# Attention over 256-token slices: PV with both key sides stationary together, and a new order of the step's work

### What does this kernel compute?

```python
# x: (4, 2048, 256), 16 heads of width 16, S = 2048
Q, K, V = proj(Wq, bq), proj(Wk, bk), proj(Wv, bv)      # (n, s, h, d)
scores = einsum('nqhd,nkhd->nhqk', Q, K) * scale         # q, k run over the 16 heads of one token:
attn = softmax(scores, axis=-1)                          # h and s have changed places (see below)
out = einsum('nhql,nlhd->nqhd', attn, V).reshape(n, s, e)
x = layernorm(x + out @ Wo.T + bo)
# second block, with x_prev = x shifted by one token
xr = mu_r * x + (1 - mu_r) * x_prev;  xk = mu_k * x + (1 - mu_k) * x_prev
out = sigmoid(xr @ W_r.T) * (square(relu(xk @ W_k.T)) @ W_v.T)
x = layernorm(x + out)
```

### What does the change do?

PV has one matmul for each group half `b` and position `u` where it had two: the stationary operand is the probabilities of both sides (128 rows, 64 columns), the moving one has 34 columns, 17 for each side, with zeros in the other side's rows. `vp` is cleared once for this. VectorE takes the result with one reciprocal and one product where it had two of each. The order of the step changes on TensorE (attention is turned before the score columns, the output projection stands before PV, both feeds before the score rows, and `feed_value` is cut in halves around the transposition of the maxima), and likewise on ScalarE, VectorE and GpSimd.

```diff
@@ setup
-        vp = [sb(f"vp{i}", [P, HALF, 2, WIDE]) for i in range(2)]
+        vp = [sb(f"vp{i}", [P, HALF, 2, SIDES * WIDE]) for i in range(2)]
-        inv_sum = sb("inv_sum", [P, GROUPS])
+        inv_sum = sb("inv_sum", [P, SIDES, HALF])
@@ sync: load_v
+                if a < 2:
+                    sp.wait_ge(cleared, a + 1)
...
-                    sp.dma_start(vp[a % 2][t * HEADS:(t + 1) * HEADS, :, :, 0:D].rearrange("h u b d -> h (u b) d"),
+                    sp.dma_start(vp[a % 2][t * HEADS:(t + 1) * HEADS, :, :, side * WIDE:side * WIDE + D].rearrange("h u b d -> h (u b) d"),
@@ tensor
-            def rows_by(dst, lhs, name, ready):
-                for i in range(2):
+            def rows_by(dst, lhs, name, ready, halves=range(2)):
+                for i in halves:
...
-                mm.then_inc(ready, 1)
+                if halves[-1] == 1:
+                    mm.then_inc(ready, 1)
@@ weigh
                 for u in range(HALF):
-                    for side in range(SIDES):
-                        keys = slice(side * SIDE, (side + 1) * SIDE)
-                        for b in range(2):
-                            first = side * 512 + u * 2 * D
-                            mm = nc.tensor.matmul(s_ps[b * SIDE:(b + 1) * SIDE, first:first + WIDE],
-                                                  probs[keys, u % TILES, u // TILES * 2 + b, :], vp[a % 2][keys, u, b, :],
-                                                  start=True, stop=True)
+                    for b in range(2):
+                        first = u * SIDE
+                        mm = nc.tensor.matmul(s_ps[b * SIDE:(b + 1) * SIDE, first:first + SIDES * WIDE],
+                                              probs[:, u % TILES, u // TILES * 2 + b, :], vp[a % 2][:, u, b, :],
+                                              start=True, stop=True)
                 mm.then_inc(weighed, 1)
@@ tensor: the step
                 if projects:
                     query(p)
-                if attends:
-                    score_columns(c)
                 if finishes:
...
                     turn_attention(o)
+                if attends:
+                    score_columns(c)
                 if projects:
                     key(p)
+                if finishes:
+                    project_o(o)
                 if attends:
...
                     weigh(c)
-                if finishes:
-                    project_o(o)
-                if ranks:
-                    score_rows(r)
                 if feeds:
                     feed_key(n)
                     feed_gate(n)
+                if ranks:
+                    score_rows(r)
                 if projects:
...
                     value(p)
+                if feeds:
+                    feed_value(n, 0)
                 if ranks:
                     turn_maxima(r)
                 if feeds:
-                    feed_value(n)
+                    feed_value(n, 1)
@@ scalar: the step
+                if finishes:
+                    take_attention_t(o)
                 if attends:
                     exp(c)
-                if finishes:
-                    take_attention_t(o)
...
+                if finishes:
+                    norm1(o)
                 if feeds:
                     take_kk(n)
                     take_r(n)
-                if finishes:
-                    norm1(o)
@@ vector
-            def take_attention(a, e):
-                cols = slice(e * HALF, (e + 1) * HALF)
-                pv = s_ps[:, e * 512:(e + 1) * 512].rearrange("p (u x) -> p u x", x=2 * D)
+            def take_attention(a):
+                pv = s_ps[:, 0:HALF * SIDE].rearrange("p (u x) -> p u x", x=SIDE)[:, :, 0:SIDES * WIDE]
+                pv = pv.rearrange("p u (s x) -> p s u x", s=SIDES)
                 dve.wait_ge(weighed, a + 1)
-                nc.vector.reciprocal(inv_sum[:, cols], pv[:, :, D]).then_inc(inv_done, 1)
+                nc.vector.reciprocal(inv_sum[:, :, :], pv[:, :, :, D]).then_inc(inv_done, 1)
...
-                nc.vector.tensor_tensor(attn[a % 2][:, cols, :], pv[:, :, 0:D], inv, ALU.mult).then_inc(attn_done, 1)
+                nc.vector.tensor_tensor(attn[a % 2][:, :, :].rearrange("p (s u) d -> p s u d", s=SIDES), pv[:, :, :, 0:D], inv,
+                                        ALU.mult).then_inc(attn_done, 1)
...
-                nc.vector.memset(vp[i][:, :, :, D:WIDE], 1.0).then_inc(tables, 1)
+                nc.vector.memset(vp[i][:, :, :, :], 0.0).then_inc(cleared, 1)
+                dve.wait_ge(cleared, i + 1)
+                for side in range(SIDES):
+                    own = vp[i][side * SIDE:(side + 1) * SIDE, :, :, side * WIDE + D:(side + 1) * WIDE]
+                    nc.vector.memset(own, 1.0).then_inc(tables, 1)
...
-                if attends:
-                    take_attention(c, 0)
-                    take_attention(c, 1)
                 if finishes:
                     take_o(o)
+                if attends:
+                    take_attention(c)
@@ gpsimd: the step
                 if finishes:
-                    if o == 0:
-                        pool.wait_ge(rest_loaded, N_REST_DMAS * DMA)
-                    add_bias(o)
+                    scales(mean_var, var_eps, rstd, shift, ln1_step, ln1_ready, x1_ready, o)
                 if feeds:
                     square(n)
-                if finishes:
-                    scales(mean_var, var_eps, rstd, shift, ln1_step, ln1_ready, x1_ready, o)
+                if attends:
+                    if c == 0:
+                        pool.wait_ge(rest_loaded, N_REST_DMAS * DMA)
+                    add_bias(c)
```

More of the change, by code:

```diff
@@ L124, in build @@
         wqk_loaded, wv_loaded, rest_loaded = sem("wqk_loaded"), sem("wv_loaded"), sem("rest_loaded")
-        zeroed, identities, tables, scaled, halved, halves = (
-            sem("zeroed"), sem("identities"), sem("tables"), sem("scaled"), sem("halved"), sem("halves"))
+        zeroed, cleared, identities, tables, scaled, halved, halves = (
+            sem("zeroed"), sem("cleared"), sem("identities"), sem("tables"), sem("scaled"), sem("halved"), sem("halves"))
         patterned, masked, masks_loaded = sem("patterned"), sem("masked"), sem("masks_loaded")
@@ L152, in build @@
         N_V = TOK * DMA
-        N_TABLES = 3
+        N_TABLES = 1 + 2 * SIDES
         block = ctx.enter_context(nc.Block())
@@ L326, in score_rows @@
                 pe.wait_ge(grouped[1], a + 1)
-                pe.wait_ge(attn_done, HALVES * a)
+                pe.wait_ge(attn_done, a)
                 scores(a, qp, kp, rows_ready)
@@ L344, in weigh @@
                 for u in range(HALF):
-                    for side in range(SIDES):
-                        keys = slice(side * SIDE, (side + 1) * SIDE)
-                        for b in range(2):
-                            first = side * 512 + u * 2 * D
-                            mm = nc.tensor.matmul(s_ps[b * SIDE:(b + 1) * SIDE, first:first + WIDE],
-                                                  probs[keys, u % TILES, u // TILES * 2 + b, :], vp[a % 2][keys, u, b, :],
-                                                  start=True, stop=True)
+                    for b in range(2):
[3 more added lines that the diff above has]
+                                              start=True, stop=True)
                 mm.then_inc(weighed, 1)
             def turn_attention(a):
-                pe.wait_ge(attn_done, HALVES * (a + 1))
+                pe.wait_ge(attn_done, a + 1)
                 pe.wait_ge(xt_taken, 2 * a)
@@ L378, in feed_gate, with feed_value @@
                 rows_by(bank_b, xr, "wr", r_ready)
[L380 to L383, removed]
+            def feed_value(n, half):
+                if half == 0:
+                    pe.wait_ge(kact_ready, n + 1)
+                    pe.wait_ge(r_taken, n + 1)
+                rows_by(bank_b, k_act, "wvv", vv_ready, (half,))
             pe.wait_ge(wqk_loaded, N_WQK_DMAS * DMA)
@@ L534, in maximum @@
                                         AX.X, ALU.max).then_inc(max_done, 1)
-            def take_attention(a, e):
-                cols = slice(e * HALF, (e + 1) * HALF)
-                pv = s_ps[:, e * 512:(e + 1) * 512].rearrange("p (u x) -> p u x", x=2 * D)
+            def take_attention(a):
+                pv = s_ps[:, 0:HALF * SIDE].rearrange("p (u x) -> p u x", x=SIDE)[:, :, 0:SIDES * WIDE]
+                pv = pv.rearrange("p u (s x) -> p s u x", s=SIDES)
                 dve.wait_ge(weighed, a + 1)
-                nc.vector.reciprocal(inv_sum[:, cols], pv[:, :, D]).then_inc(inv_done, 1)
-                dve.wait_ge(inv_done, HALVES * a + e + 1)
+                nc.vector.reciprocal(inv_sum[:, :, :], pv[:, :, :, D]).then_inc(inv_done, 1)
+                dve.wait_ge(inv_done, a + 1)
                 dve.wait_ge(at_ready, max(a - 1, 0))
-                inv = inv_sum[:, cols].rearrange("p (g o) -> p g o", o=1).broadcast_to([P, HALF, D])
```

(4 more changed lines are left out.)

### What does the profiler show before the change?

The page is one execution under the profiler, slowest core; times in us unless marked ns, Lnnn a source line. Parts: engine busy times, 40 slices in busy tenths (PEclk is TensorE's granted clock), DMA queues, the critical chain, the costliest instruction groups (busy, mean ns, idle before and its releaser), DMA issues.

```text
span 723.3 us, 32580 instructions
## 1 busy us (share of the span) xinstructions
PE 641.8 (89%) x14368; PEld 541.5 (75%) x14368; DVE 402.2 (56%) x876; ACT 262.5 (36%) x482; POOL 266.7 (37%) x395
## 2 busy tenths in 40 slices
PE   4687999899997999989999899999999999877853
PEld 3576778787886888878778788787878878666642
DVE  2334546665664666666556466565666646645442
ACT  1222424344442444434444244343443324333321
POOL 0002214344442444434444244443444424343431
PEclk9989989999999999999999999999999989989987
DMA  8543524444343445443434344444444434421001
GB/s 222 129 83 78 115 44 106 101 99 103 77 105 64 98 96 106 106 102 97 103 77 105 71 97 93 102 100 103 91 94 95 86 68 106 92 54 29 27 15 29
DMA packets 199596, 64.51 MB, mean 89 GB/s; under 512 B 144160, under 2 KB 186656, under 8 KB 199456
## 3 DMA queue, kind: packets, MB, share of 16 engines
q1 hardware_dynamic: 199136, 61.39, 39.7%
q10 hardware_dynamic: 320, 1.05, 0.6%
HBM read 27.27 MB, written 16.78 MB: 61 GB/s over the span
## 4 chain that ended last, share of the span: by engine, by line
PE 75%; issue 11%; SPq 5%; POOL 3%; DMA 3%; DVE 2%; ACT 1%; POOLq 0%; ACTq 0%
PE bank_a L277 14%; PE bank_b L270 14%; PE s_ps L319 13%; PE bank_c L270 9%; PE s_ps L349 8%; PE bank_b L277 7%; PE bank_a L270 6%; PE bank_c L290 4%; SPq L191 2%; SPq L211 2%; DMA qp<-max_t 2%; DMA bv_row<-bv 1%; POOL xb L638 1%; POOL rstd L647 1%; DVE stats L548 1%
## 5 line engine op out<-in xcount | busy, mean ns | idle before, releaser
L672 POOL TENSOR_TENSOR k_act<-k_relu 128x512 f32<-128x512 f32 x32 | 33.2, 1039 | 248.2 <-ACT k_relu L467 247.0
L638 POOL TENSOR_TENSOR xb<-xrow,bo_row 128x512 f32<-128x512 f32 x32 | 95.3, 2977 | 36.7 <-DMA xrow<-x_tok 36.7
L467 ACT ACTIVATE k_relu<-bank_a 128x512 f32<-128x512 f32 x32 | 19.1, 597 | 217.0 <-PE bank_a L277 217.0
L349 PEld LDWEIGHTS s_ps<-vp,probs 64*64 64x64 f32 x4096 | 67.1, 138 | 30.4 <-issue 30.3
L349 PE MATMUL s_ps<-vp,probs 64*64 64x17 f32 x4096 | 71.4, 210 | 18.5 <-issue 15.5
L533 DVE TENSOR_REDUCE maxima<-s_ps 128x32 f32<-128x2048 f32 x32 | 73.1, 2284 | 15.7 <-PE s_ps L319 15.4
L270 PE MATMUL bank_c<-wo_sb,attn_t 128*128 128x256 f32 x256 | 75.8, 445 | 5.2 <-issue 4.5
L277 PE MATMUL bank_a<-xk,wkk_sb 128*128 128x256 f32 x256 | 68.9, 414 | 9.2 <-DVE xk L571 7.0
L519 DVE TENSOR_TENSOR v_sb<-bank_a,bv_row 128x512 f32<-128x512 f32 x32 | 22.1, 691 | 93.4 <-PE bank_a L270 86.5
L442 ACT ACTIVATE probs<-s_ps 128x2048 f32<-128x2048 f32 x32 | 60.2, 1882 | 36.5 <-PE s_ps L319 36.5
L277 PE MATMUL bank_a<-xt,wqk_by_parity 128*128 128x256 f32 x256 | 62.4, 387 | 11.6 <-DVE b_col L604 9.2
(11 more groups left out here) (63 smaller groups left out, 964.6 us busy)
## 6 DMA issues: line engine op xcount, KB each, us to landing
xt<-x_t SPq DMA_DIRECT2D x32, 256.0 KB, 3.1
q_raw<-full SPq DMA_DIRECT2D x128, 64.0 KB
k_raw<-full SPq DMA_DIRECT2D x128, 64.0 KB
v_dram<-v_sb SPq DMA_DIRECT2D x32, 256.0 KB
vp<-v_dram SPq DMA_DIRECT2D x256, 32.0 KB, 2.8
xrow<-x_tok SPq DMA_DIRECT2D x32, 256.0 KB
y_out<-y SPq DMA_DIRECT2D x32, 256.0 KB
qp<-max_t SPq DMA_DIRECT2D x64, 8.0 KB
```

What stands on the lines that cost most here:

```text
L349: mm = nc.tensor.matmul(s_ps[b * SIDE:(b + 1) * SIDE, first:first + WIDE], probs[keys, u % TILES, u // TILES * 2 + b, :], vp[a % 2][keys, ...
L467: nc.scalar.activation(flat(k_relu), bank_a[:, :], ACT.Relu).then_inc(kk_taken, 1)
L638: nc.gpsimd.tensor_tensor(xb[:, :, :], xrow[a % 2][:, :, :], bias, ALU.add).then_inc(xb_ready, 1)
L672: nc.gpsimd.tensor_tensor(k_act[:, :, :], k_relu[:, :, :], k_relu[:, :, :], ALU.mult).then_inc(kact_ready, 1)
```

### How long did it take before?

| What | Before |
|---|---|
| median of 2 runs | 727.97 us (723.02 to 732.92) |
| profiled execution, its own time | 725.11 us |
| its span in the profile | 723.3 us |
| TensorE matmuls (PE) | 641.8 us busy (89%), x14368 |
| TensorE weight loads (PEld) | 541.5 us busy (75%), x14368 |
| VectorE (DVE) | 402.2 us busy (56%) |
| ScalarE (ACT) | 262.5 us busy (36%) |
| GpSimd (POOL) | 266.7 us busy (37%) |
| mean granted TensorE clock | 0.952 |

### What was expected?

The prediction took the settled part to be bound by TensorE, a chain of matmul groups with PE working over 90%. With PV unchanged, 728 - 8 (pauses) - 5 (other waits) = 715 us, range 700 to 733.

### What happened to the run time?

Run time went down by 6.9%.

The kernel after takes 679.39 us (median of 11 runs, 675.54 to 683.07) against 732.92 us of the kernel before beside it (median of 10 runs, 723.02 to 741.94): a ratio of 0.931, 95% interval 0.926 to 0.936. Medians and the spreads beside them are of all executions, while ratios and their intervals leave out slow ones (over 1.5% above the fastest of the same kernel), so a ratio is not quite that of the medians beside it. The profiled execution of the kernel after took 681.2 us and has a span of 679.4 us, 43.9 us less than the profiled span of before, which was among the shorter executions of its kernel (725.11 us by its own time).

The account below looks back on a forecast made before the run.

Parts of the forecast that it names:

- other waits: TensorE's wait for gate_tanh (3.8 us) and smaller ones beside it: the new order puts other matmuls in front, -5 us.
- the pause term: TensorE's 24.8 us of idle time put down to issue in PV and the scores shrinks by a third, -8 us.
- PV itself: PV on TensorE: unchanged within 0.3 us a step; 0 us, 10 us either way, over 32 steps.
- The feared way to a slower kernel: PV's two column tiles sharing 128 rows don't overlap: 4.0 us, 64 us more, 779 us; slower by over 2%: 0.10.
- The new path of the maxima: Maxima on DVE take 2.29 us; value and half of feed_value, 2.6 us, lie before their transposition: just enough.

### Why was the prediction wrong: the pauses were the right place, and their price was missed by a factor of five?

The forecast was 715 us, from 728 - 8 us of pauses - 5 us of other waits; measured were 679.39 us against 732.92 us, 7% less. The main cause of the gain is that TensorE stands still less often for want of instructions, and that its clock then falls less often. The step of the prediction that failed is the size of the pause term: 8 us were taken, and the pauses gave back 24.0 us by themselves and some 16 us more through the clock. In the profiles, idle time put down to issue went from 31.7 us in 27 pauses to 7.7 us in 6, 24.0 us less. The mean granted clock rose from 0.952 to 0.973; the part of full clock that was missing is 0.048 x 723.3 = 34.7 us before and 0.027 x 679.4 = 18.3 us after, 16.4 us less (an estimate, since some low clock falls on idle time at the ends). 24.0 + 16.4 = 40.4 of the 43.9 us between the two spans; the 0.09 us by which an undisturbed step is shorter gives some 3 us more.

- **PV itself was forecast unchanged, and is.** The forecast took 62 ns for each tile and instruction, from four tiles of 64x64 with 17 moving columns, and held that two tiles of 128x64 with 34 would cost the same, 32 instructions each. PV takes 1.99 us in either form, and an undisturbed step 18.80 us before and 18.71 us after. The feared way to a slower kernel, two column tiles over the same 128 rows that do not overlap (PV at 4.0 us), did not come.
- **The pauses: the step that failed.** The prediction took a third of the 24.8 us of pauses in PV and the scores, since instructions fell by 14% and dense stretches moved apart. All pauses put down to issue fell by three quarters; in PV and the scores they fell from 24.8 to 5.1 us. The relation is not one of proportion: with the new PV alone in the old order the kernel took 695.85 us with 14.3 us of pauses, with the new order alone 701.49 us with 15.0 us. Either half of the change removes over half of the time in pauses, so neither could be priced by its share of the instructions.
- **The clock behind a pause was left out of the sum.** In the kernel before, a pause of 1.33 us in PV was followed by a stretch of mean clock 0.73 in which the output projection took 3.08 us for 1.92; the step lost 3.16 us in all. Not every pause does this: of 17 pauses of over 1 us between 60 and 640 us, nine had the lower clock behind them. The mean clock of 0.952 stood in the table of before, and nothing in the sum asked what a recovered pause gives back through it.
- **The other waits, forecast at -5 us, gave nothing.** The wait for gate_tanh fell from 3.8 to 2.3 us, that for the exponential from 2.9 to 0; but k_act (2.9 us), the maxima (from 0.9 to 2.6 us), the turned attention behind x1t (from 0.9 to 2.6 us) and the attention before the score rows (from 1.6 to 3.8 us) took their place. All waits of TensorE for other engines and for DMA together went from 39.3 to 40.5 us. They were never part of a settled step: between 100 and 600 us, TensorE's idle time is all "issue" in either kernel, but for 0.4 us before. In the first and last steps, where the others lie, the new order moved them from one place to another.
- **The new path of the maxima is just long enough in a settled step,** as forecast: 2.29 us on DVE, over at 329.52 us, and their transposition's weights load at 329.60 us. The 2.6 us of waiting for the maxima lie outside 100 to 600 us.
- **What shows that it is the supply of instructions.** TensorE's instructions are brought by a DMA queue of their own, q8, in packets of 256. In the traces of the kernels before and after and of four variants, 103 of 105 pauses put down to issue lie at the first instruction of such a block (give or take five), and each ends 1.1 to 1.7 us after its packet landed; no block began sooner than 1.1 us after its landing. The variants show what brings the pauses. With 32 score matmuls done twice, so that TensorE has as many instructions as before, the kernel after took 764.34 us: 26 us more for the work, the rest for 47.5 us of pauses and the slow clock behind them. With no matmul added, but 64 instructions a step of waits that are already fulfilled among the large matmuls, it took 695.88 us, and pauses came back, in the scores too, where nothing was added (18.8 us in 16). With the old PV's matmuls in the new order there were 15.0 us of pauses, with as many in one longer dense stretch 47.5 us. With two such waits behind each score matmul the same 64 instructions a step were added, but the scores ran over five times as long, 8.23 us for 1.52: 944.79 us, and no such pause at all. A pause thus depends on how many instructions come in a short time, and this is what both halves of the change lower: from the first score column to the last score row of a step TensorE needed a block every 3.0 us before and every 4.5 us after, and in no trace did two packets start less than 3.3 us apart. By the Trainium skill, Runtime: NRT & Kernel Launch, section "Instruction fetch mechanics", instructions are fetched in blocks of 256 by the sequencer's own DMA queue, and the cost of a new block is mostly hidden. The size of the blocks agrees with the packets here, 16 fewer for 4,096 instructions fewer; the cost does not: pauses of up to 2.45 us in the kernel before, and of 3.58 us with the score matmuls done twice.

Open: which move of the new order matters most was not tried, and the order changed on four engines at once. Why nine pauses of the kernel before had the lower clock behind them and eight had not stays open. The median of the kernel before, 732.92 us, lies 7.8 us over its profiled execution of 725.11 us, so the profile shows less than the whole gain; 14 other executions of it had a mean clock of 0.933 to 0.953 for 0.952 in the profile, which points the same way, but their pauses were not seen.

### What carries over to other kernels?

When TensorE is over 90% busy with short matmuls, read the pauses put down to issue as a supply of instructions that runs dry, count the instructions of each dense stretch, and prefer forms with fewer, larger ones even when the array time of the stretch does not change. Whether it is the supply can be seen in the trace: the pauses then lie a whole number of 256 instructions apart. Set dense stretches apart with large matmuls, and take no waits or repeated work lightly, even where the array has time for it. Price a pause with the slow clock that can follow it: here one of 1.33 us cost 3.16 us, one of 1.42 us only itself, and over the two profiles 24.0 us of pauses went with some 16 us of clock. Look also at where a wait lies: here those outside the pauses stood in the first and last steps alone, and a new order only moved them.

### What did the runs show of the hardware?

PV took 1.99 us as 128 instructions in four 64x64 tiles with 17 moving columns and as 64 instructions in two 128x64 tiles with 34: with 64 stationary columns and few moving ones, the time goes with the instructions in each tile (32 in both), about 62 ns each, and a tile of 128 rows and 34 columns is not dearer than one of 64 rows and 17.

TensorE's instructions came in blocks of 256, one packet of 16 KB each, at least 3.3 us apart, and a block could begin no sooner than 1.1 us after its packet had landed (743 blocks in seven traces). Where a block was used up before the next was there, TensorE stood still at the border of the two.

Waits that are already fulfilled are cheap beside large matmuls and very dear beside small ones. Two in the program behind each of 64 score matmuls (one instruction in the trace) stretched 1.52 us to 8.23 us, (8.23 - 1.52) / 64 = 105 ns for each matmul of the program, the last 3.1 us of it at the lower clock; eight behind each large matmul (four instructions) left the undisturbed step at 18.8 us.
